# Two stage boundaries and the last stage's loads rearranged in a two-layer gated network

## The diff under test

The keys, values, zero blocks and query halves of the second attention are made in the experts' stage, by PE, VectorE and ScalarE, two keys' products in front of the last expert's second product and the rest behind it. The experts' stage ends in a barrier without drains. The last two steps of the second attention take over the halves of the last stage's first two maps. In the last stage a map is split in two halves of 2 groups each, behind the first two evictions of the product two ahead of its use, and the order of the maps is changed; three memsets go to POOL; factors of the first unit are made in front of the first weights; the first product of a row block is begun with 7 of the 8 parts; rows are loaded two blocks ahead. The buffers of the attention's `wv` and `wq` become those of the last stage's first two split maps.

```diff
@@ experts, tensor
+                elif x + 1 == E:
+                    e.wait_ge(s["x_act"], E)
+                    e.wait_ge(s["x_vec"], E)
+                    for n in range(2):
+                        A.tensor_keys(*heads[n], banks[n])
...
+            for n in range(2, len(heads) + 2 * BATCH):
+                if n >= len(banks):
+                    e.wait_ge(A.s["k_out"], n - len(banks) + 1)
+                if n < len(heads):
+                    A.tensor_keys(*heads[n], banks[n % len(banks)])
+                else:
+                    A.tensor_values((n - len(heads)) // 2, n % 2, banks[n % len(banks)])
@@ experts, scalar and vector
+                if x + 1 == E:
+                    A.scalar_query()
...
+            A.vector_blank()
+            A.vector_query()
+            for n in range(len(heads)):
+                A.vector_keys(*heads[n], banks[n % len(banks)])
+            for n in range(len(heads), len(heads) + 2 * BATCH):
+                A.vector_values((n - len(heads)) // 2, n % 2, banks[n % len(banks)])
...
-            e.tensor_tensor(K.idle[:, 0:1], K.idle[:, 1:2], K.idle[:, 1:2], ALU.add)
...
-        nc.all_engine_barrier()
+        nc.all_engine_barrier(sem_only=True)
@@ attention
+        for i, m in enumerate((1, 1, 2, 3) if maps_ahead else ()):
+            at(UNITS + m, "maps", i // 2, i % 2)
@@ Fused
-    MAPS = ("W_invT", "W_Q", "router_w1T", "W_K", "V_fwd", "W_fwd", "W_inv_exp", "V_inv", "W_OT", "U_fwd", "U_inv", "bT")
+    MAPS = ("W_Q", "router_w1T", "W_invT", "W_K", "V_fwd", "W_OT", "W_fwd", "W_inv_exp", "V_inv", "U_fwd", "U_inv", "bT")
+    def scalar_split(self, n, half, home):
+        a, s, w, ks = self.nc.scalar, self.s, self.wide(n), slice(2 * half, 2 * half + 2)
+        a.wait_ge(s[f"w_in{n % 3}"], 16 * (n // 3 + 1))
+        a.activation(home[:, 0, ks, 0:w], self.stage[n % 3][:, ks, 0:w], ACT.Copy, scale=WS).then_inc(s["w_hi"], 1)
@@ fused_experts, scalar (vector alike)
             for c in range(len(products)):
-                while n < ahead[c]:
-                    split_map(n)
-                    n += 1
                 for m in range(KT):
...
+                    if m < 2:
+                        split_map(c + 2, m)
@@ fused_experts, tensor
                 if t == 0:
+                    e.wait_ge(s["p_lo"], NJ * b + NJ - 1)
+                    split(range(NJ - 1), True)
                     e.wait_ge(s["p_lo"], NJ * b + NJ)
-                split3(nc, out[:, :], lambda h, j: prodT[:, h, j, ts_], lambda h, j: up[:, h, j, :], range(NJ),
-                       stop=False)
+                    split(range(NJ - 1, NJ), False)
...
             folded(0)
+            e.wait_ge(s["c_lo"], NC + 1)
+            factors(0, 0)
             weights(0)
@@ fused_experts, sync
+            for b in (1, 2):
+                e.wait_ge(s["w_lo"], 2 * (9 + b))
+                nrm.sync_load(b, src)
             for b in range(NB):
-                if b + 1 < NB:
-                    if b + 1 >= NX:
-                        e.wait_ge(s[f"st{(b + 1) % NX}"], 16 * ((b + 1) // NX))
-                    nrm.sync_load(b + 1, src)
+                if 1 <= b < NB - 2:
+                    e.wait_ge(*stored(s, NX, b - 1))
+                    nrm.sync_load(b + 2, src)
```

More of the change, by code:

```diff
@@ L79, in __init__ @@
         self.zs = [sb(f"zs{i}", [P, 2, D], F16) for i in range(2)]
-        self.zT = [sb(f"zT{i}", [P, 2, KT, BLK], F16) for i in range(nturned)]
+        self.zT = [zT0 if zT0 and i == 0 else sb(f"zT{i}", [P, 2, KT, BLK], F16) for i in range(nturned)]
         self.stats = sb("stats", [P, TPB, 6], F32)
@@ L243, in __init__, with tensor_keys @@
         self.wk = self.x[2 if layer else 4]
-        self.wv = ctx.enter_context(nc.sbuf_tensor(f"at{layer}_wv", [P, KT, D], F32))
+        self.wv, self.wq = wv if layer else sb("wv", [P, KT, D]), wq
         if layer:
             self.ctxb = [self.x[g][:, :, 0:CTX + P] for g in (3, 4)]
+            self.KTn = [sb(f"KT{g}", [P, KT, CTX]) for g in range(BATCH)]
+            self.V, self.VR = [sb(f"V{g}", [P, D]) for g in range(BATCH)], [sb(f"VR{g}", [P, KT, P]) for g in range(BATCH)]
+    def tensor_keys(self, g, m, out):
+        e, s = self.nc.tensor, self.s
+        e.wait_ge(s[f"kctx_in{g}"], 16)
+        e.wait_ge(s["wk_in"], 16)
+        for i in range(KT):
+            mm = e.matmul(out[:, 0:CTX], self.wk[:, i, m * P:(m + 1) * P], self.ctxb[g][:, i, 0:CTX],
+                          start=(i == 0), stop=(i == KT - 1))
+        mm.then_inc(s["k_mm"], 1)
@@ new lines, in tensor_values, with vector_blank @@
+    def tensor_values(self, g, rest, out):
+        e, s = self.nc.tensor, self.s
+        e.wait_ge(s[f"rctx_in{g}"], 16)
+        e.wait_ge(s["wv_in"], 16)
+        keys = slice(CTX, CTX + P) if rest else slice(0, P)
+        for i in range(KT):
+            mm = e.matmul(out[:, :], self.ctxb[g][:, i, keys], self.wv[:, i, :], start=(i == 0), stop=(i == KT - 1))
+        mm.then_inc(s["v_mm"], 1)
+    def vector_blank(self):
+        for g in range(BATCH):
+            self.nc.vector.memset(self.VR[g][:, :, :], 0.0).then_inc(self.s["own"], 1)
+        self.nc.vector.wait_ge(self.s["own"], BATCH)
@@ new lines, in vector_keys, with vector_values @@
+    def vector_keys(self, g, m, bank):
+        v, s = self.nc.vector, self.s
+        v.wait_ge(s["k_mm"], KT * g + m + 1)
+        v.tensor_copy(self.KTn[g][:, m, :], bank[:, 0:CTX]).then_inc(s["k_out"], 1)
+    def vector_values(self, g, rest, bank):
+        v, s = self.nc.vector, self.s
+        v.wait_ge(s["v_mm"], 2 * g + rest + 1)
+        if rest:
+            for h in range(HG):
+                rows = slice(HD * h, HD * h + HD)
+                out = v.tensor_copy(self.VR[g][rows, :, rows],
+                                    bank.rearrange("p (g h n) -> p g h n", g=KT, h=HG)[rows, :, h, :])
+        else:
+            out = v.tensor_copy(self.V[g][:, :], bank)
+        out.then_inc(s["v_out"], 1)
@@ L338, in attention @@
             if b == 0:
[L339 to L344, removed]
+                at(-1, "stats", 0, 0)
+                if L0:
                     at(-1, "biases", 0, 0)
@@ L349, in attention @@
                         at(-1, what, 0, t + 1)
-                    if t == 0:
+                    if t == 0 and L0:
                         at(-1, "split", 0, 0)
@@ L558, in piece @@
                     e.copy(to, bank_of["o", n][:, :]).then_inc(s["o_hi"], 1)
+                elif what == "maps":
+                    maps_ahead.scalar_split(B, k, maps_ahead.early[B])
             def exps(i, part):
@@ L661, in piece @@
                                     ALU.subtract).then_inc(s["o_lo"], 1)
+                elif what == "maps":
+                    maps_ahead.vector_split(B, k, maps_ahead.early[B])
                 elif what == "finish":
@@ L688, in keys @@
                     o.then_inc(s["k_out"], 1)
[L690 to L693, removed]
+            if L0:
+                for g in range(BATCH):
+                    zeros = e.memset(VR[g][:, :, :], 0.0)
+                zeros.then_inc(own, 1)
+                e.wait_ge(own, next(step))
             for what in plan[-1]:
@@ L1320, in __init__ @@
                                        sb("wt", [P, E * self.NS], F32))
-        self.xg = [sb(f"xg{i}", [P, 2, KT, P], F16) for i in range(self.NG)]
+        self.xg = [sb(f"xg{i}", [P, 2, KT, P], F16) for i in range(2 * self.NS)]
         self.w1 = sb("h1_0", [P, 2, KT, 2 * EI], F16)
@@ L1410, in experts @@
         ob = [ps(f"o{i}", [P, 512]) for i in range(2)]
+        X.xg += [sb(f"xg{i}", [P, 2, KT, P], F16) for i in range(2 * NS, NG)]
         to, wt, xg, xgot = X.to, X.wt, X.xg, X.xgot
@@ L1417, in experts @@
         o32 = [sb(f"oo{i}", [P, NS, D], F32) for i in range(2)]
+        banks = [b[:, :] for b in tr] + [b[:, j, :] for b in gu for j in range(2)]
+        heads = [(g, m) for g in range(BATCH) for m in range(KT)]
         halves = lambda bank: bank[:, :].bitcast(F16).rearrange("p (h k n) -> p h k n", h=2, k=KT)
@@ L1640, in fused_experts @@
         czs = [sb(f"czs{i}", [P, 2, KT, BLK], F16) for i in range(2)]
-        h32 = [sb(f"h{i}", [P, KT, BLK], F32) for i in range(2)]
+        h32 = [F.h0, sb("h1", [P, KT, BLK], F32)]
         prodT = sb("prodT", [P, 2, NJ, BLK], F16)
@@ L1664, in fused_experts @@
         up0, up1 = (lambda h, m: up[:, h, m, :]), (lambda h, m: up[:, h, KT + m, :])
[L1667 to L1671, removed]
+        maps = ((wq, 0), (f0, 0), (inv, 0), (wk, 0), (f1, 0), (wo, 3), (f0, 4), (f1, 5), (f0, 6), (f1, 7), (f0, 8), (f1, 9))
+        products = ((wq, f0, into(router[0]), 2, 0), (inv, wq, into(inv_q), 3, 0), (inv, wk, into(inv_k), 4, 0),
+                    (inv_q, f0, into(router[1]), 4, 2), (wq, f1, into(left[0]), 5, 0), (wk, f0, into(right[0]), 7, 0),
+                    (inv_q, f1, into(left[1]), 8, 0), (inv_k, f0, into(right[1]), 9, 3), (f1, wo, up0, 10, 0),
                     (f0, wo, up1, 11, 0))
         NC = KT * len(products)
```

(113 more changed lines are left out.)

78 lines of the change are left out of this document (44 added, 34 removed).

## The computation

```python
x = x + tanh(g_xattn[0]) * L0_xattn(layernorm(x), ctx, mask)      # 16 heads, 154 keys
x = x + tanh(g_ffn[0])   * L0_ffn(layernorm(x))                   # shared expert + 64 experts, top 8, 256 rows each
x = x + tanh(g_xattn[1]) * L1_xattn(layernorm(x), ctx)            # no mask, no biases, no output map
x = x + tanh(g_ffn[1])   * L1_ffn(layernorm(x))
# L1_xattn: Q = z @ wq.T; K = ctx @ wk.T; V = ctx @ wv.T; softmax(Q K^T / sqrt(32)) V
# L1_ffn:   Q = z @ W_Q.T; K = z @ W_K.T; invQ = Q @ W_inv.T; invK = K @ W_inv.T; two branches of
#           prod = (Qside @ V) * cumsum(Kside @ W); weights = softmax(gelu(Qside @ r1.T + b1) @ r2.T + b2)
#           out = ((prod * weights) @ U + weights @ b) / n, the second times alpha, their sum @ W_O.T
```

## Where the time went without the edit

| what | value |
|---|---|
| measured time, median of 3 | 3027.94 us (3025.33 to 3032.67) |
| profiled execution | 3016.54 us, span 3014.8 us |
| PE, DVE, ACT, POOL busy | 91%, 55%, 50%, 38% |
| mean granted TensorE clock | 0.967 |
| experts' last product begins, second attention's first query product begins | 1641.58 us, 1693.52 us |
| last matmul of the second attention begins, first of the last stage begins | 2090.83 us, 2104.65 us |
| last stage: the map products and hidden products end, block 0 begins | about 2264 us, 2271.72 us |
| block 7: PE waits for the last low half of the products (POOL fe_prodT L2096) | 4.0 us, once |
| one wait of the blocks (POOL's and DVE's work ahead of it), 2470 to 2480 us | PE busy 8.00 of 10 us, granted clock 0.83 |

### One profiled run, no edit

How to read it: one execution, slowest core, us unless ns; L and a number is a source line. 1 busy time by engine, 2 the same in 40 slices (tenths; PEclk the granted TensorE clock), 3 DMA queues, 4 the chain that set the end, 5 groups by cost and what they waited for, 6 DMA issues and landing times. The chain is left out here.

```text
span 3014.8 us, 48119 instructions
## 1 busy us (share of the span) xinstructions
PE 2730.7 (91%) x18398; PEld 1527.8 (51%) x18398; DVE 1664.3 (55%) x2725; ACT 1519.0 (50%) x3644; POOL 1157.6 (38%) x917
## 2 busy tenths in 40 slices
PE   5889887999999999999997688887889999999998
PEld 3545443444444477777775445453334444444443
DVE  5788875655555355665564488886443322343231
ACT  3888884333322166666665388886233222322221
POOL 1445451364545656666665134344001111110111
PEclk9999998999999999999999799998999999999999
DMA  4012004211110299999998110103100000000000
GB/s 147 19 34 65 33 15 145 69 44 50 48 45 29 87 293 284 288 289 290 282 291 215 49 43 29 57 20 125 67 32 1 28 29 17 12 29 28 28 1 28
DMA packets 152275, 277.79 MB, mean 92 GB/s; under 512 B 19952, under 2 KB 28912, under 8 KB 152048
## 3 DMA queue, kind: packets, MB, share of 16 engines
q1 hardware_dynamic: 115184, 207.39, 19.9%
q0 software_dynamic: 36864, 67.34, 10.6%
HBM read 198.86 MB, written 75.89 MB: 91 GB/s over the span
## 5 line engine op out<-in xcount | busy, mean ns | idle before, releaser
L761 POOL TENSOR_TENSOR at_p<-at_s,at_rs 128x1024 f32<-128x1024 f32 x128 | 242.9, 1898 | 508.5 <-DVE at_rs L678 495.2
L1242 POOL DMA_INDIRECT ids<-sh_tk,sh_su x256 | 270.1, 1055 | 268.5 <-PE sh_gu L53 88.3
L53 PE MATMUL ex_gu<-ex_xT,ex_h 128*128 128x256 f16 x3072 | 347.5, 273 | 1.9 <-ACT ex_xT L1474 1.7
L53 PE MATMUL sh_gu<-sh_zT,sh_wgu 128*128 128x512 f16 x1536 | 340.8, 382 | 0.7 <-DVE sh_wgu L1148 0.7
L53 PEld LDWEIGHTS ex_gu<-ex_xT,ex_h 128*128 128x128 f16 x3072 | 301.2, 98 | 51.2 <-ACT ex_xT L1474 1.9
L2096 POOL TENSOR_TENSOR fe_prodT<-fe_pp,fe_prodT 128x512 f16<-128x512 f32 x64 | 75.7, 1183 | 629.5 <-ACT fe_prodT L1863 629.5
L571 ACT ACTIVATE at_s<-at_s,at_mx 128x154 f32<-128x154 f32 x768 | 315.9, 422 | 0.2
L1554 POOL DMA_INDIRECT xp<-ex_oo,ex_to x128 | 240.5, 1879 | 176.2 <-ACT ex_oo L1503 137.6
L53 PEld LDWEIGHTS sh_gu<-sh_zT,sh_wgu 128*128 128x128 f16 x1536 | 149.9, 98 | 177.8 <-issue 4.4
L415 PE MATMUL at_g<-id,at_p 128*128 128x128 f32 x1280 | 207.9, 290 | 30.7 <-POOL at_p L762 28.1
L1376 DVE SCALAR_TENSOR_TENSOR ex_h<-ring,ex_h 128x1024 f16<-128x1024 f32 x128 | 151.1, 1222 | 149.7 <-ACT ex_h L1366 149.7
(11 more groups left out here) (266 smaller groups left out, 4909.9 us busy)
## 6 DMA issues: line engine op xcount, KB each, us to landing
ring<-L_ffn_expert_gate_up_w SPq DMA_DIRECT2D x64, 1024.0 KB, 7.6
ring<-L_ffn_expert_down_w SPq DMA_DIRECT2D x64, 512.0 KB, 8.9
ring<-x SPq DMA_DIRECT2D x24, 1024.0 KB, 7.3
x<-ring SPq DMA_DIRECT2D x16, 1024.0 KB, 5.1
zrows<-sh_zs SPq DMA_DIRECT2D x32, 256.0 KB, 2.0
xp<-ring SPq DMA_DIRECT2D x8, 1024.0 KB, 5.1
ring<-xp SPq DMA_DIRECT2D x8, 1024.0 KB, 7.4
out<-ring SPq DMA_DIRECT2D x8, 1024.0 KB, 5.1
```

The source lines that it names most:

```text
L53: mm = nc.tensor.matmul(out, lhs(a, k), rhs(b, k), start=start and i == 0 and j == 0, stop=stop and i == n - 1 and j == 2)
L761: e.tensor_tensor(main, sb_[:, :, 0:P], rb[:, :, None].broadcast_to([P, HH, P]), ALU.mult)
L1242: e.indirect_dma_start(ids, bass.IndirectOffsetOnAxis(slotu[b % 2][:, t, j:j + 1], 0), pair[b % 2][:, t, j, :], None, bounds_check=SLOTS - ...
```

## A guess before measuring

TensorE was taken to set the end, with its idle time and the slow clock after it to be won. Terms of 14 + 9 - 2 + 24 + 4 + 20 + 5 = 74 us, from 3027.94 us, gave 2954 us, range 2940 to 2974.

## Timing with the edit

New time over old: 0.976, so faster.

The changed kernel takes 2956.73 us, the median of 4 runs (2953.50 to 2961.60), beside 3030.31 us (3025.33 to 3033.86) of the kernel before in the same comparison: a ratio of 0.976, 95% interval 0.9739 to 0.9781, so 73.6 us less. The forecast was 2954 us, with a range of 2940 to 2974 us.

The account below looks back on a forecast made before the run.

Parts of the forecast that it names:

- Late rows held the weighing: Blocks of the last stage: loads two ahead remove late statistics, 14.3 us in 6 waits, and about 6 of slow clock: 20 us.
- Map products: Last stage: eviction waits behind whole-map splits, 9.4 and 7.4 us, nearly all go; cold starts return about 9: together 24 us.
- Experts to attention: Before the second attention: statistics begin near 1671.5, the first query product near 1684 instead of 1693.52: about 10 us won.
- the values: Second attention: the values' work leaves the first four units, estimated to win 4 us more.
- Attention to last stage: Between these stages: the 11.9 us wait for the first three maps shrinks to the barrier, about 2.5 us: 9 us won.
- the attention's tail has room for the four half splits: End of the second attention: the first two maps' half splits fit there, at a cost of perhaps 2 us.
- The barrier that was to be left there: Start of the last stage: what remains of the 11.9 us wait for maps, about 2.5 us.
- First weights: Weights of block 0, last stage: the first factors fill the wait for the routing, winning 4 us.
- The last block: Block 7 of the last stage: its last product begins early, winning 4 to 5 us, summed as 5.
- The slow clock: TensorE's slow matmuls after idle stretches: about 9 us won back in the map products, about 6 in the blocks.
- The sum: Whole kernel: 14 + 9 - 2 + 24 + 4 + 20 + 5 = 74 us won, from 3027.94 us.
- The way to slower that the prediction named: In-order queues: new work blocks old; 80 us of such waits would give about 3040 us; chance of slower 0.01.

## Looking back

### Why the prediction was right, and where its steps missed

The main cause of the 73.6 us is idle time of TensorE in the last stage, and the slow matmuls behind each idle spell. The ten products of maps with what hangs on them won 25.6 us (160.4 to 134.8 us) and the eight blocks 21.6 us (703.1 to 681.5 us), 47 of the 74.6 us that the traces account for. With the rows again loaded one block ahead and all else as changed, the stretch of the blocks was 24.1 us longer and the kernel took 2980.07 us; with each map split whole, ahead of the evictions (the copies out of TensorE's accumulator banks) and right behind the row work (statistics and normalized rows of the first block) and the small work (routing and bias operands) in one piece, the map products were 21.0 us longer and the kernel took 2981.51 us.

**Late rows held the weighing (forecast 20 us, measured 21.6 us).** Right, in size and reason. VectorE's statistics stood ahead of a weighing in one queue and waited for rows asked for too late; 14.3 us of waits and some 7 us of slow matmuls went.

**Map products (forecast 24 us, measured 25.6 us).** The size is right, the reason only half. The forecast named evictions that stand behind whole-map splits. Splits moved ahead of the evictions, still in halves, cost only 4.2 us; row and small work back in one piece cost 1.5 us; both with whole maps cost 21.0 us. With two accumulator banks and 2.6 us per part product there was room for one of these, and not for both at one place with the maps whole; what the whole-map instruction itself costs was not run alone. In the kernel before, the four long waits came where a whole map of 2.3 us stood on VectorE behind other work and in front of two evictions: small work of some 4 us (3.3 us waited), statistics of some 3.4 us (4.1 us), and normalized rows (6.1 and 3.3 us). The run with whole maps behind stacked row and small work was still 4.6 us short of the kernel before; its waits at the same places were 1.9, 4.2, 4.0 and 3.4 us. The kernel before had three memsets of some 1.2 us together in the small work and, by its order of maps, two whole splits in front of the product that waited 6.1 us; these two differences stand at the two waits that were 3.5 us longer in sum, though neither was run alone.

**Experts to attention (forecast 10 us plus 4 us for the values, measured 11.1 us and 4.9 us).** The first term was right. The first query product follows the request for the rows by 18.5 us instead of 29.9 us. The forecast had the rows landing 8 us after the request; the statistics began after 5.8 us. With the query halves alone back in the attention the request-to-product time grew by 3.0 us. From the first query product to the last scores it went from 381.3 to 376.3 us, the 4.9 us; a second profile of the kernel before gives 380.6 us and so 4.3 us. The gain is complete at the fifth group of scores, 42.8 us behind the first query product before and 37.9 us after, which fits the values' leaving the first four units, but the values were not moved alone.

**Attention to last stage (forecast 9 us won between the stages, 2 us lost in the attention's tail, from its last scores to its last transposes; measured 8.2 and 4.8 us).** The failed step is "the attention's tail has room for the four half splits, at a cost of perhaps 2". VectorE had idle time there, but the splits were put in its in-order queue ahead of the last unit's copies: the first of those stood behind one half split and the second behind another. VectorE first stood idle for 3.3 us, as its half split waited for ScalarE's high half with the copies behind it, and TensorE's product with the values waited 3.9 us for them instead of 1.1 us. With the splits moved back to the last stage's start, the attention's tail was 15.2 us instead of 20.9 us and the time from there to the first product of maps 10.0 us instead of 5.6 us, and the part of the run from the last expert's second product to the end was 2.0 us shorter. Of the 5.7 us, 2.8 us are wait, and the rest is slower matmuls, which the forecast's 2 us left out. So these splits ahead gave no gain here; 3.8 of the 8.2 us between the stages came without them, from having only two maps to split, in halves, before the first product. The barrier that was to be left there, forecast at 2.5 us, held TensorE for 3.7 us. The Trainium skill, page "PSUM — Partial Sum Buffer", section "Engine vs sequencer instructions", says that the queues of ScalarE, VectorE and GpSimd are strict FIFO. The trace agrees: the copy of VectorE starts at 2082.56 us, as the split that began at 2081.41 us and took 1.23 us ends.

**First weights (forecast 4 us, measured 2.5 us).** A mis-sized term. The factors moved ahead fill the wait for the routing and spare the slow start (the first 12 matmuls took 4.44 us before, 2.75 us after), but the first weighing still comes right behind the weights' transposes, and waits 1.7 us for their eviction, where the transposes waited 2.5 us before.

**The last block (forecast 5 us, measured 5.5 us).** Right: the wait of 4.0 us went, and with it a start in which 24 matmuls took 6.72 us instead of 5.34 us.

**The slow clock.** In the map products TensorE was busy 140.57 us before and 131.96 us after for the same work, and the granted clock rose from 0.91 to 0.98; in the first product before, matmuls came 0.43 us apart at first, later 0.22 us, which are the steps of 1.2 and 2.4 GHz for 512 columns. The Trainium skill, page "TensorE: Matmul & The Clock Gate", section "Part 1: The HAM clock gate", says that the throttled state is the default and activity releases it; by that, a removed wait can also give back slow matmuls. The trace agrees: 8.6 of the 25.6 us are such matmuls (forecast about 9), 17.0 us are idle time. Not each wait has this price: behind the four waits of 0.5 to 1.3 us in the run with halved maps ahead of the evictions, 24 matmuls took 5.3 us, as they do without a wait.

**The sum (forecast 74 us, measured 73.6 us)** is nearer than its terms: the tail and the first weights lost 4.3 us against the forecast, and the other terms gained about as much, so a part of the hit is luck. The way to slower that the prediction named, new work that blocks old work in an in-order queue, did occur in the attention's tail, but for a few us and not the 80 us that it was priced at; against gains of 74 us that price gives 3034 us, and not the 3040 us that were stated.

### What to carry to other kernels

Count, for each place in an in-order queue, all the work that stands between two evictions against the time that the free banks give; here pieces that cost 4.2 and 1.5 us one by one cost 21.0 us together and with whole-map instructions, so spread them over the evictions. Idle time of an engine is no room by itself: work put ahead there must stand behind what the critical chain still needs from that queue, above all if it has to wait for another engine first. Load two blocks ahead as soon as a buffer is free, and price a removed wait with the slow matmuls behind it.

### What the runs showed of the hardware that was not expected

Two profiles of the same program differ by 17.3 us (3014.8 and 3032.1 us). In the slower one ScalarE has four waits put down to "remote", 25.3 us in total, within the shared stage, where TensorE (5.3 us), GpSimd (12.3 us) and VectorE (10.9 us) stop as well, and the last expert's second product begins 18.5 us later. All profiles of the changed kernel and its variants have three or four of them, 19.2 to 29.6 us; what they wait for was not tried. The medians differ by 73.6 us and the profiles without the earlier stages by 73.4 to 74.6 us, so the halts do not make the gain, but a pair of profiles must be compared stretch by stretch, not by the spans.

The barrier at the experts' end released the engines 5.6 us after the rows were asked for where it had drains (1663.62 to 1669.19 us), and 1.9 us after where it had semaphores alone (1675.50 to 1677.44 us). As the rows' DMA ended the statistics' wait at 1681.30 us, a wait as long as the older barrier would not have shown much; that was not tried alone.
